# Embedding bags and an MLP: 23 halves and 360 gathers in place of 24 and 320, and VectorE's work in smaller pieces

**Profiler page.** One profiled execution on the slowest core, in us unless ns is written; L12 is line 12 of the kernel. 1 busy time (PEld: TensorE's weight loads), 2 busy tenths in 40 slices (PEclk: granted clock), 3 DMA queues, 4 the chain that ended last, 5 costly groups with the idle time before them and its releaser, 6 DMA issues.

```text
span 582.2 us, 16762 instructions
## 1 busy us (share of the span) xinstructions
PE 542.2 (93%) x6892; PEld 416.1 (71%) x6892; DVE 446.8 (77%) x430; ACT 416.2 (71%) x524; POOL 436.3 (75%) x331
## 2 busy tenths in 40 slices
PE   0429999999999999999999999999999999999998
PEld 0317788777778777777887887777787787777543
DVE  4896689689889699699699799798897898870300
ACT  3876788788788688789689698796887878860002
POOL 7787887888888788788788788888888887876000
PEclk9978999999999999999999999999999999999999
DMA  7231423423334233333323324234233333317000
GB/s 206 55 111 25 147 53 87 142 68 110 102 86 139 64 102 112 88 81 111 88 81 111 87 81 117 77 88 142 54 103 120 84 116 86 109 31 171 0 0 0
DMA packets 26364, 52.89 MB, mean 91 GB/s; under 512 B 8163, under 2 KB 9443, under 8 KB 26340
## 3 DMA queue, kind: packets, MB, share of 16 engines
q1 hardware_dynamic: 16100, 42.07, 23.2%
q0 software_dynamic: 10240, 10.51, 9.4%
HBM read 52.55 MB, written 0.00 MB: 90 GB/s over the span
## 4 chain that ended last, share of the span: by engine, by line
PE 57%; DVE 27%; issue 7%; ACT 7%; DMA 1%; SPq 0%; DVEq 0%
PE ps_sum L718 29%; PE ps_sum L728 15%; DVE rest L378 7%; PE ps_count L686 6%; DVE onehot_h L389 6%; DVE counts L413 5%; PE ps_count L789 5%; ACT onehot_h L545 5%; DVE onehot_q L389 5%; DVE lo L383 1%; ACT hi_mid L555 1%; PE ps_sum L817 1%; DMA idx_y<-in_r_idx 1%; ACT counts L563 1%; DVE bag_rows L463 1%
## 5 line engine op out<-in xcount | busy, mean ns | idle before, releaser
L306 POOL DMA_INDIRECT rows<-in_L_rec_emb,idx_rows x320 | 434.6, 1358 | 98.7 <-issue 97.2
L718 PE MATMUL ps_sum<-counts,hi_mid 128*128 128x258 fp8e3 x2352 | 298.5, 282 | 0.1
L718 PEld LDWEIGHTS ps_sum<-counts,hi_mid 128*128 128x128 bf16 x2352 | 221.3, 97 | 69.4 <-issue 20.9
L563 ACT ACTIVATE counts<-ps_count 128x490 int32<-128x490 f32 (+1 forms) x288 | 165.2, 687 | 53.2 <-PE ps_count L686 41.0
L728 PE MATMUL ps_sum<-counts,lo 128*64 128x258 fp8e3 x2352 | 157.6, 282 | 0.0
L728 PEld LDWEIGHTS ps_sum<-counts,lo 128*64 128x64 bf16 x2352 | 124.6, 109 | 17.3 <-issue 6.2
L413 DVE CAST counts<-ps_count 128x490 int32<-128x490 f32 x144 | 86.7, 647 | 59.9 <-PE ps_count L686 47.7
L545 ACT ACTIVATE onehot_h<-onehot_h,worth 128x4312 bf16<-128x4312 bf16 x23 | 89.5, 3889 | 28.5 <-DVE onehot_h L389 28.5
L383 DVE TENSOR_TENSOR lo<-rest 128x896 bf16<-128x896 f32 x84 | 91.7, 1092 | 2.9
L378 DVE TENSOR_TENSOR rest<-values 128x896 f32<-128x896 f32 x84 | 91.1, 1084 | 0.7
L555 ACT ACTIVATE hi_mid<-rest 128x896 bf16<-128x896 bf16 x84 | 80.4, 957 | 14.0 <-DVE rest L378 14.0
(11 more groups left out here) (43 smaller groups left out, 54.8 us busy)
## 6 DMA issues: line engine op xcount, KB each, us to landing
values<-in_L_rec_emb SPq DMA_DIRECT2D x84, 448.0 KB, 3.9
rows<-in_L_rec_emb,idx_rows POOLq DMA_INDIRECT x320
counts<-in_L_rec_W SPq DMA_DIRECT2D x2, 768.0 KB, 8.8
idx_y<-in_r_idx SPq DMA_DIRECT2D x2, 360.0 KB, 5.2
w<-in_L_rec_W SPq DMA_DIRECT2D x1, 512.0 KB
counts<-in_L_rec_W SPq DMA_DIRECT2D x1, 512.0 KB, 11.5
idx_in<-in_r_idx SPq DMA_DIRECT2D x1, 160.0 KB, 2.5
bias<-in_L_rec_b SPq DMA_DIRECT2D x1, 2.0 KB
```

The costliest lines, as they stand in the source:

```text
L306: nc.gpsimd.indirect_dma_start(rows[:, g % SLOTS, j, :], None, emb_rows, bass.IndirectOffsetOnAxis(ap=idx_rows[:, t - TG0, n, j:j + 1].bit ...
L563: last = nc.scalar.activation(counts[hb][:, :, 2 * s * BS + g:2 * (s * BS + n) - 1 + g:2], count_bank(t, hb, s)[g][:, 0:n * CH].rearrange( ...
L718: nc.tensor.matmul(ps_sum[hb][:, 0:BH], hi_mid[:, k, c, :, :].rearrange("p a d -> p (a d)"), count_bytes[hb][:, k * PC + c, 0:F, :], start ...
```

**Timings so far.**

| | before |
|---|---|
| time, median of 3 runs | 583.92 us |
| the profiled execution: its own time | 583.99 us |
| the profiled execution: span of its trace | 582.2 us |
| busy: TensorE matmul / VectorE / ScalarE / GpSimd | 542.2 / 446.8 / 416.2 / 436.3 us |
| first one-hot compare starts | 10.30 us |
| last sum matmuls end, last layers begin | 541.65 us |
| one compare for `onehot_h` / `onehot_q` (L389) | 2.38 / 3.08 us |
| one subtraction (L378, L383) | 1.08 / 1.09 us |

**Computes.**

```python
pooled = jax.vmap(lambda w, i: w[i].mean(axis=1), in_axes=(0, 1), out_axes=1)(emb, idx)
cat = pooled.reshape(B, -1)                  # 512 x 1024
h = jax.nn.relu(cat @ W0 + b0)               # 512
h = jax.nn.relu(h @ W1 + b1)                 # 256
out = h @ W2 + b2                            # 1
return out[:, 0]
```

**Change tried.**

- The second half of table 11 is no longer done by TensorE: its two bags of 128 samples are gathered as well, which makes 23 halves and 18 bags of 20 gathers, 360 in all. They are summed into `split_rows`, turned by TensorE at the end and copied to their place in `dense_sum`. The halves after which VectorE sums a bag are set anew.
- The indices of tables 0 and 1 are loaded first by transfers of their own, then the gathers' indices, then those of tables 2 to 11. The index work of tables 2 to 6 and 7 to 11 moves from the first half into the second to fifth halves (`spread_indices` after halves' casts in (0,1) and (1,1), the turn and `find_qh` in (1,0) and (2,0)). Its scratch moves to other buffers (not shown).
- The first half counts into three pairs of banks, not two, and its first casts come ahead of the first split.
- The compare for `onehot_h` is cut in 3 instructions and that for `onehot_q` in 4; each subtraction of 896 columns in two of 448.

```diff
     TU = TD // 2
-    NH = 2 * TD
+    NH = 2 * TD - 1
     C = (T - TD) // 2
...
+    PIECE_CUTS = (slice(0, PC * D // 2), slice(PC * D // 2, PC * D))
+
+    H_PIECES, Q_PIECES = (0, 8, 15, 22), (0, 6, 11, 17, 22)
+
...
     def slot_sums_in(u):
-        return [g for g in range(NG) if min(-(-(66 * g + 22) // 41), NH) == u]
+        return [g for g in range(NG) if min(-(-(3 * g + 1) // 2), NH) == u]
...
-        def count_bank(t, hb, s):
-            return ps_count[s % 2 if isinstance(t, int) and t == 0 and hb == 0 else s % BANKS]
+        def count_bank(s):
+            return ps_count[s % BANKS]
         ps_h0 = [ps_count[0][0], ps_count[0][1], ps_count[1][0], ps_count[1][1]]
-        INDEX_PARTS = ((0, 2, ps_sum[1]), (2, 7, ps_count[2][0]), (7, TD, ps_count[2][1]))
+
+        INDEX_PARTS = ((0, 2), (2, 7), (7, TD))
+        assert all(t1 - t0 <= TS for t0, t1 in INDEX_PARTS)
         assert M0 == 4 and M1 == 2
         idx_landed = sem("idx_landed")
+        late_idx_landed = sem("late_idx_landed")
         gather_idx_landed = sem("gather_idx_landed")
...
             bags = r_idx.rearrange("b t j -> b (t j)")
+            def load_indices(c0, c1, landed):
+                for h in range(2):
+                    sp.dma_start(idx_y[64 * h:64 * h + 64, :, c0:c1],
+                                 bags[h * (B - SHARED):h * (B - SHARED) + SHARED, c0:c1].rearrange("(y r) c -> y r c", r=R6)
+                                 ).then_inc(landed, 16)
+
+            load_indices(0, INDEX_PARTS[0][1] * J, idx_landed)
             sp.dma_start(idx_in[:], bags[:, TG0 * J:T * J].rearrange("(n p) c -> p n c", p=P)).then_inc(gather_idx_landed, 16)
-            for h in range(2):
-                sp.dma_start(idx_y[64 * h:64 * h + 64, :, :],
-                             bags[h * (B - SHARED):h * (B - SHARED) + SHARED, 0:TD * J].rearrange("(y r) c -> y r c", r=R6)
-                             ).then_inc(idx_landed, 16)
+            load_indices(INDEX_PARTS[0][1] * J, TD * J, late_idx_landed)
+
...
                     dve.wait_ge(mid_made, NP * t)
-                nc.vector.tensor_tensor(rest[:, k % 2, :], values[:, k % 3, :], values_hi[k % 3],
-                                        ALU.subtract).then_inc(rest_made, 1)
+                for c in PIECE_CUTS:
+                    last = nc.vector.tensor_tensor(rest[:, k % 2, c], values[:, k % 3, c], values_hi[k % 3][:, c], ALU.subtract)
+                last.then_inc(rest_made, 1)
                 dve.wait_ge(rest_made, NP * t + k + 1)
                 dve.wait_ge(piece_used, NP * t + k + 1)
-                nc.vector.tensor_tensor(lo[:, k, :], rest[:, k % 2, :], rest_hi[k % 2],
-                                        ALU.subtract).then_inc(lo_made, 1)
+                for c in PIECE_CUTS:
+                    last = nc.vector.tensor_tensor(lo[:, k, c], rest[:, k % 2, c], rest_hi[k % 2][:, c], ALU.subtract)
+                last.then_inc(lo_made, 1)
...
                 dve.wait_ge(counted, (2 * t + hb) * STEPS)
-                compare(onehot_h, index_h, CH, t, hb, 0, YP // 2).then_inc(onehot_h_made, 1)
-                compare(onehot_q, index_q, P, t, hb, 0, YP // 2).then_inc(onehot_q_made, 1)
+                for i, (t0, _) in enumerate(INDEX_PARTS):
+                    if t == t0 and hb == 0:
+                        dve.wait_ge(index_h_made, i + 1)
+                        dve.wait_ge(index_q_made, i + 1)
+                for y0, y1 in zip(H_PIECES, H_PIECES[1:]):
+                    last = compare(onehot_h, index_h, CH, t, hb, y0, y1)
+                last.then_inc(onehot_h_made, 1)
+                for y0, y1 in zip(Q_PIECES, Q_PIECES[1:]):
+                    last = compare(onehot_q, index_q, P, t, hb, y0, y1)
+                last.then_inc(onehot_q_made, 1)
...
             first_one_hots()
-            for t in range(TD + 2, T):
+            for t in range(TD + 1, T):
                 gather_indices(t)
...
                 gather_indices(TG0)
-            for i in (1, 2):
-                spread_indices(i)
+            for s in range(BANKS):
+                keep(0, 0, s)
             split(0, 0)
-            for s in range(STEPS):
+            for s in range(BANKS, STEPS):
                 keep(0, 0, s)
...
                 split(0, k)
-            find_qh(1)
-            find_qh(2)
-            dve.wait_ge(index_h_made, 3)
-            dve.wait_ge(index_q_made, 3)
...
                 keep_burst(2)
+                if (t, hb) == (0, 1):
+                    dve.wait_ge(late_idx_landed, 32)
+                if (t, hb) in ((0, 1), (1, 1)):
+                    spread_indices(t + 1)
+                if (t, hb) in ((1, 0), (2, 0)):
+                    find_qh(t)
                 if comparing:
...
                     keep_burst(t, 1, 2)
+                if part is not None:
+                    keep_q(part)
                 if half_after:
...
                     keep_burst(t + 1, 0, 2)
+                if part is not None:
+                    spread_low(part)
                 if half_after:
...
-                t0, t1, bank = INDEX_PARTS[i]
+                t0, t1 = INDEX_PARTS[i]
                 pe.wait_ge(spread_made, 4 * i + 4)
-                for t in range(t0, t1):
-                    at = (t - t0) * 2 * YP
+                if i > 0:
+
+                    pe.wait_ge(half_kept, 2 * i + 2)
+                    pe.sem_inc(pe_gate, 2)
+                for t in range(t1 - t0):
+                    at = t * 2 * YP
                     for k in range(2):
-                        last = nc.tensor.matmul(bank[:, at:at + 2 * YP].rearrange("p (h y) -> p h y", h=2), spread[:, k, t, :],
-                                                chosen, start=(k == 0), stop=(k == 1))
+                        last = nc.tensor.matmul(ps_sum[1][:, at:at + 2 * YP].rearrange("p (h y) -> p h y", h=2),
+                                                spread[:, k, t, :], chosen, start=(k == 0), stop=(k == 1))
                 last.then_inc(turned, 1)
...
                     pe.wait_ge(onehot_q_made, 2 * t + hb + 1)
-                back = 2 if first else BANKS
-                if s >= back:
-
-                    pe.wait_ge(kept[0], (2 * t + hb) * STEPS + s - back + 1)
-                    pe.wait_ge(kept[1], (2 * t + hb) * DVE_STEPS + s - back + 1 - sum(x <= s - back for x in ACT_STEPS))
+                if s >= BANKS:
+
+                    pe.wait_ge(kept[0], (2 * t + hb) * STEPS + s - BANKS + 1)
+                    pe.wait_ge(kept[1], (2 * t + hb) * DVE_STEPS + s - BANKS + 1 - sum(x <= s - BANKS for x in ACT_STEPS))
                 for yy in range(n):
                     for g in range(2):
-                        last = nc.tensor.matmul(count_bank(t, hb, s)[g][:, yy * CH:(yy + 1) * CH],
+                        last = nc.tensor.matmul(count_bank(s)[g][:, yy * CH:(yy + 1) * CH],
                                                 onehot_q[64 * g:64 * g + F * J, (s * BS + yy) // 2, :, (s * BS + yy) % 2],
...
                 pe.sem_inc(pe_gate, 1)
+                if hb == 1 and isinstance(t, int) and t < len(INDEX_PARTS):
+
+                    pe.wait_ge(index_h_made, t + 1)
+                    pe.sem_inc(pe_gate, 1)
+
...
                     if following is not None:
-                        if b == 0 and hb == 0:
-                            pe.wait_ge(index_h_made, len(INDEX_PARTS))
-                            pe.sem_inc(pe_gate, 1)
                         for s in range(b * BANKS, b * BANKS + BANKS):
...
                     sum_lo(k)
+                if part is not None:
+                    turn_indices(part)
                 sum_hi_mid(4)
...
-            turn_indices(1)
-            turn_indices(2)
-
-            with pe.Fori(0, TD - 2) as t:
-                half(t, 0, (t, 1))
+            half(0, 0, (0, 1))
+            for t in (0, 1):
                 half(t, 1, (t + 1, 0))
-            half(TD - 2, 0, (TD - 2, 1))
+                half(t + 1, 0, (t + 1, 1), part=t + 1)
+            half(2, 1, (3, 0))
+            half(3, 0, (3, 1))
+            with pe.Fori(3, TD - 2) as t:
+                half(t, 1, (t + 1, 0))
+                half(t + 1, 0, (t + 1, 1))
             half(TD - 2, 1, (TD - 1, 0))
```

More of the change, by code:

```diff
@@ L77, in embedding_bags_mlp @@
     QSHIFT = 10
+    assert H_PIECES[-1] == Q_PIECES[-1] == YP // 2
     assert all(int((v + 0.5) * 2 ** QSHIFT / CH) + r >> QSHIFT == v // CH for v in range(V) for r in (-1, 0, 1, 2))
@@ L133, in embedding_bags_mlp @@
         gathered_sum = sb("gathered_sum", [P, C, B], F32)
+        TS = 5
+        spread = gathered_sum[:].rearrange("p c b -> p (c b)")[:, 0:TS * P].bitcast(BF16).rearrange(
+            "p (k t c) -> p k t c", k=2, t=TS)
         identity = sb("identity", [P, P], F32)
@@ L149, in embedding_bags_mlp @@
         y = sb("y", [1, B], F32)
[L152 to L160, removed]
+        NI, NL = TS * 2 * YP, R6 * TS * J
+        scratch = dense_sum[:].bitcast(I32)[:, 3 * B:TU * B]
```

(61 more changed lines are left out.)

**Outcome.** Faster: a run takes 2.3% less time than it did.

The changed kernel takes 570.68 us (median of four runs, 568.82 to 572.03) against 584.27 for the kernel before: a ratio of 0.9765, with a 95% interval of 0.9732 to 0.9798. It is faster, as forecast, but by 13.6 us and not by 24, and just outside the range.

The account below looks back on a forecast made before the run. The prediction took TensorE to bound the kernel from the first full half on, provided the gathers did not become the bound. Its sum was 583.9 - 21.0 - 15 + 5 + 6 + 0.7 = 559.6, say 560 us, range 551 to 570.

Parts of the forecast that it names:

- Dropping one of 24 halves takes 21.0 us: TensorE's path of halves: two halves follow each other in 41.97 us, so one fewer saves 21.0 us.
- About 15 us in the head, ahead of the second half: Kernel's start: earlier first compare, three count banks and no index work delaying the first half save about 15 us.
- 5 us for the index work in the second to fifth halves: Index work moved ahead of those halves' compares, with VectorE almost full, was taken to cost 5 us.
- The pieces "mostly hidden", 6 us for them: Cut VectorE instructions: about 0.1 us per further piece, mostly hidden; halves already waiting for weighed one-hots lengthen, 6 us.
- 0.7 us for turning the bags of the dropped half at the end: Kernel's end: turning the split bags was said to add 0.7 us.
- Gathers at 1.42 us each with pieces, the last one at about 517 us, in time: GpSimd's 360 gathers: shorter pieces bring the mean to about 1.42 us, ending before use near 537 us.
- the rival of a slower kernel: Pieces do not help the gathers, about 53 are left near 517 us, kernel about 607 us; chance of slower 0.05.
- A gather takes 1.82 us beside a subtraction and 0.94 us beside anything else: GpSimd gathers: 1.82 us beside a subtraction, others 0.94, apparently waiting for the VectorE operation under way.

**Why the prediction was right in direction and too low by 10.7 us.**

**The main cause: the time that the added pieces cost VectorE, about 0.08 us each, was not hidden: TensorE waited for it, and then its clock fell.** With only the compares and subtractions cut, the kernel before went from 583.09 to 600.47 us, 17.4 us slower. VectorE has slack on average, but not in an even half (the first half of a table) when a bag sum of 2.4 us stands at the end of the odd half before it: there it works without a pause from one compare to the next, 22.16 us in the kernel before against the 20.63 us that a half takes TensorE. The cut put fifteen more instructions in this stretch and made it 1.14 us longer, and two more in the compare that ends it, another 0.13. The seven waits of TensorE for weighed one-hots grew from 0.67 to 0.84 us each to 1.89 to 2.07, from 5.0 to 13.6 us in all, and four of the halves behind them took 1.44 us more at a granted clock of 0.92. That the place of the sums made the pieces dear is shown by the changed kernel with only the seven sums moved to the ends of even halves: 550.34 us in place of 570.68, no such wait and no lower clock in the later halves, pieces and all. With 17.4 us for the pieces in place of the 6 that were forecast, the prediction's own sum gives 571 us; that it comes so close is partly luck, as smaller errors in other terms cancel.

Point by point:

- **Dropping one of 24 halves takes 21.0 us**: right in itself, an undisturbed half is 20.63 us in both traces. But the stretch from the second half's counts to the last ones took 461.63 us with 21 intervals and 461.75 with 22: the other halves gave all of it back, to the waits and slow halves named above and to the moved index work.
- **About 15 us in the head, ahead of the second half**: right, also by its path. The first compare starts at 7.16 us in place of 10.30, and the counts of the second half begin 15.8 us earlier.
- **5 us for the index work in the second to fifth halves**: a little low. Without the work of those ten tables the changed kernel takes 563.75 us, about 6.9 us less.
- **The pieces "mostly hidden", 6 us for them**: the step that failed. The cost of one piece (estimated at 0.1 us) was about right, and so was the place of the loss, halves that already waited. The term was mis-sized: the pieces alone cost the kernel before 17.4 us. In the seven full stretches nothing was hidden: seventeen added instructions made each wait about 1.2 us longer, and even at the estimated 0.1 us each they would have come to 1.7 us, seven times over. The fall of the clock behind four of these waits, 5.8 us, was not in the sum at all.
- **0.7 us for turning the bags of the dropped half at the end**: right. From the end of the sum matmuls to the end of the span it was 40.55 us and is 41.30.
- **Gathers at 1.42 us each with pieces, the last one at about 517 us, in time**: right in the main. They took 1.076 us and at least 0.30 us between two, 1.38. The last one ended at 525.1 us, later than forecast, after waits of 10.8 us for its first indices and 15.7 us for free slots, and nothing waited for it. With whole compares and subtractions the same kernel takes 619.70 us, the last gather ending at 589.4: the rival of a slower kernel was real, and it is the pieces that avert it.
- **A gather takes 1.82 us beside a subtraction and 0.94 us beside anything else**: read too simply. Beside a whole compare one took 2.69 us.

So the pieces were needed and dear at once. In the kernel before, the gather that started at 250.07 us during a compare took 2.69 us, the one at 253.07 during a subtraction 1.82, and the one at 257.32 during a bag sum, which has one input, 0.94. The first two each ended about 0.82 us after the VectorE instruction that was under way. In the changed kernel gathers beside halved subtractions took at most 1.40 us, as 1.29 at 206.83, and beside the cut compares at most 1.55. That agrees with the Trainium skill, "SBUF — State Buffer", sections "Who interferes with whom" and "Summary: rules for kernel authors", by which a VectorE instruction with two inputs in SBUF contends with a GpSimd instruction that reads SBUF, and the one that came second is blocked until the other ends.

Here a pair of subtractions went from 2.13 us to 2.26 to 2.33 us, start to start, with two more instructions, and the two compares from 5.29 to 5.64 us with five more: 0.07 to 0.1 us for each. That agrees with the Trainium skill, "Vector Engine (DVE) Microarchitecture Reference", section 5.2, "Measured stream behaviour on trn2", which states a fixed cost of about 75 ns per instruction beside the time per column.

**What to carry to other kernels.**

An engine's slack has to be read in the stretch where another engine waits for it: an average of 77% busy said nothing of the seven even halves behind a bag sum, where VectorE had none. Where a row already shows a short wait, price every addition ahead of it in full, times the number of such waits, and add what a longer idle time does to TensorE's clock. Before paying for cuts that help another engine, look whether a piece of work that can also be done later, here a bag sum, stands in the full stretch; moving seven of them was worth about 20 us. After that the gathers were nearly the bound: VectorE waited 12.1 us for the last of them, and TensorE 0.6 us.

**What was not expected of the hardware.**

- In the kernel before, TensorE's clock did not fall after any of the seven waits of 1.57 to 1.76 us (subtractions cut) or 1.15 to 1.34 us (compares cut), but it fell after four of the seven waits of 1.89 to 2.07 us with both cut, and each time the next half took 22.07 to 22.12 us in place of 20.63. So the two cuts together cost 17.4 us and singly 6.5 and 3.4. Why some of these waits are followed by a slow stretch and others of the same length are not (in the changed kernel 22.07 us after a wait of 1.94, 20.63 after one of 2.06) stays open.
- How much cuts on VectorE help GpSimd, and that the two kinds differ: in the kernel before the mean gather fell from 1.358 us to 1.212 with the subtractions cut, for 6.5 us of kernel time, to 1.165 with the compares cut, for 3.4 us, and to 1.074 with both. With both, GpSimd had so much time left that it waited 64.6 us for free slots.
